# Cards of the sure tiles gathered by GpSimd in chunks of two, and routing steps of a fused decoder placed anew

## The edit

GpSimd itself gathers the sure tiles' cards, with an indirect transfer per tile whose row indices VectorE writes into a new tile `card_row`; two tiles make a chunk, and a gather of rows waits for its own chunk alone. SyncE's loop for them, and ScalarE's wait for all 40, are gone. In the order of step 16 the routing steps stand closer together on VectorE, and GpSimd has six of its 24 scattering steps there instead of in step 17. The order of the drain is written anew for GpSimd, ScalarE, TensorE and VectorE.

```diff
--- before.py
+++ after.py
@@ -228,6 +228,7 @@
         row_now = at_home("row_now", [1, E], I32)
         plan = at_home("plan", [1, 2, NJ], I32)
         f = at_home("plan_f", [P, 2, NJ])
+        card_row = at_home("card_row", [P, N_SURE], I32)
@@ -263,6 +264,7 @@
         added = sem("added")
         out_stored = sem("out_stored")
         PLAN_SURE, PLAN_LATE = 17, 18
+        CHUNK = 2
@@ -487,19 +489,15 @@
                 for e in range(E // 2):
                     load_weights(e)
 
-            def load_cards(i):
-
-                for lo, hi in (((0, N_FIRST), (NJ - N_OUT, NJ)), ((N_FIRST, NJ - N_OUT),))[i]:
-                    with sp.Fori(lo, hi) as j:
-                        row = sp.value_load(plan[0:1, 1, bass.ds(j, 1)], min_val=0, max_val=E * CAP)
-                        sp.dma_start(cards[:, bass.ds(j, 1)].rearrange("p o c -> p (o c)"), cards_dram[bass.ds(row, P), :]) \
-                          .then_inc(cards_in[i], 16)
+            def load_late_cards():
+
+                with sp.Fori(N_FIRST, NJ - N_OUT) as j:
+                    row = sp.value_load(plan[0:1, 1, bass.ds(j, 1)], min_val=0, max_val=E * CAP)
+                    sp.dma_start(cards[:, bass.ds(j, 1)].rearrange("p o c -> p (o c)"), cards_dram[bass.ds(row, P), :]) \
+                      .then_inc(cards_in[1], 16)
 
             def other_weights():
 
-                sp.wait_ge(plan_step, PLAN_SURE)
-                sp.wait_ge(carded, 16 * N_CARDS[0])
-                load_cards(0)
                 for e in range(E // 2):
                     announce(e)
                 after(sp, tL, "x_out", B, 0)
@@ -517,7 +515,7 @@
                     sp.dma_start(cards_dram[bass.ds(row, P), :], pads[:, :]).then_inc(padded, 16)
                 sp.wait_ge(plan_step, PLAN_SURE + PLAN_LATE)
                 sp.wait_ge(padded, 16 * (E + 1))
-                load_cards(1)
+                load_late_cards()
 
             def none():
                 return
@@ -626,10 +624,22 @@
                 return
                 yield
 
+            def sure_at(j):
+                return j if j < N_FIRST else j - (NJ - N_OUT) + N_FIRST
+
+            def sure_cards(c):
+
+                if c:
+                    pool.wait_ge(cards_in[0], 16 * CHUNK * c)
+                for k in range(CHUNK * c, CHUNK * (c + 1)):
+                    j = k if k < N_FIRST else k - N_FIRST + NJ - N_OUT
+                    pool.indirect_dma_start(cards[:, j, :], None, cards_dram[:, :],
+                                            bass.IndirectOffsetOnAxis(ap=card_row[:, k:k + 1], axis=0)).then_inc(cards_in[0], 16)
+
             def gather(j, q):
 
                 if j < N_FIRST or j >= NJ - N_OUT:
-                    pool.wait_ge(cards_in[0], 16 * N_SURE)
+                    pool.wait_ge(cards_in[0], 16 * CHUNK * (sure_at(j) // CHUNK + 1))
                 else:
                     pool.wait_ge(cards_in[1], 16 * N_LATE)
                 if j >= 2:
@@ -672,19 +682,28 @@
 
             def late():
 
-                pool.wait_ge(cards_in[0], 16 * N_SURE)
                 yield from scatter_cards(1)
 
             def tiles():
 
                 after(pool, tC1, "rows_out", GROUPS[0][1], 0)
                 after(pool, tC1, "stored", GROUPS[0][1], 0)
+                pool.wait_ge(carded, 16 * N_CARDS[0])
+                pool.wait_ge(plan_step, PLAN_SURE)
                 for j in range(4):
+                    if j % CHUNK == 0:
+                        sure_cards(j // CHUNK)
+                        yield
                     gather(j, j % 2)
                     yield
+                sure_cards(2)
+                yield
                 for j in range(N_DRAIN):
                     gather(j + 4, j % 2)
                     yield
+                    if (j + 3) * CHUNK < N_SURE:
+                        sure_cards(j + 3)
+                        yield
                     scatter(j, j % 2)
                     yield
 
@@ -933,7 +954,6 @@
 
             def tiles():
 
-                act.wait_ge(cards_in[0], 16 * N_SURE)
                 rows_sb(0, 0)
                 yield
                 for j in range(N_DRAIN):
@@ -1803,6 +1823,7 @@
                 yield from plan_link(dve.tensor_reduce(f[:, 1, lo:lo + n], of(val), AX_X, ALU.add))
                 yield from plan_link(dve.tensor_scalar(f[:, 1, lo:lo + n], f[:, 1, lo:lo + n], float(E * CAP), None, ALU.add))
                 if sure:
+                    dve.tensor_scalar(card_row[:, :], f[:, 1, 0:N_SURE], table("row"), None, ALU.add)
                     dve.tensor_copy(plan[:, :, 0:N_FIRST], f[0:1, :, 0:N_FIRST])
                     yield from plan_link(dve.tensor_copy(plan[:, :, NJ - N_OUT:NJ], f[0:1, :, N_FIRST:N_SURE]))
                 else:
@@ -1873,24 +1894,24 @@
 }
 DRAIN = {
     "SP": "dd",
-    "Pool": "dxdxdxxxxxxxdxxxxxxxxxxxxxxxxxxxxxppppppppxx",
-    "ScalarE": "dddxxddxxxddxxxxdxxdxxxxxdxdxpxxxxxxxxxxxxxxxxxxxxxxxxxxxxxxxxxxxxxx",
-    "TensorE": "dddxdxdxdxdxxdxdxxdxxdxdxxdxxdxxxxxdxdxxxxxxxxxxxxxxxxxxxxxxxxxxxxxxxxxxxxxxxxxxxxxxxxp",
-    "VectorE": "ddddddddxxddddxxddxxddxdddxxxdpppppppppppppxxpppppppppxxxxxxxxxxxxxxxxpppppppppppppppppppppppppppppp"
+    "Pool": "dxddxxxxxxxxxxxxdxxxxxxxxxxxxxxxxxxxxxxxxxxxxxxxxxppppppppxxx",
+    "ScalarE": "dddxddxxxddxxxdxxdxxxxdxxdxxpxxxxxxxxxxxxxxxxxxxxxxxxxxxxxxxxxxxxxxx",
+    "TensorE": "ddddxdxdxdxdxxdxdxxdxxdxdxxdxxxxxdxxdxxxxxxxxxxxxxxxxxxxxxxxxxxxxxxxxxxxxxxxxxxxxxxxxxp",
+    "VectorE": "ddddddddxddxddxxddxddxdddxxdxppxppppppppppppxxppppppppxxxxxxxxxxxxxxxxpppppppppppppppppppppppppppppp"
                "p",
 }
 ROUTE = {
     16: {
         "SP": "bbddDD",
-        "Pool": "dbcddbcbcbrrrrdrrbrrrDr",
-        "ScalarE": "brcbcdbdbdbbccddcbbccddbbdbdbddcDDD",
-        "TensorE": "dbdcbcbdcbdbdbcrdbbdcdcbbdcdbcdbdbcdbdbcbcdcdcbbDD",
-        "VectorE": "bbcrcrddrdrdrrrcrrbrbrbrbbrcrrddcrcrdrdrbcbrrbrbrbrcdrdrdrdrbbrbrbrcrrddrcrrbbrddcbbdddccbbbccccbbbb"
+        "Pool": "dbcddbcbcrrrrbrrrrrrdrrbrrrDr",
+        "ScalarE": "rbcbcdbdbdbbccddcbbccddbbdbdbddcDDD",
+        "TensorE": "dbdcbcbdcbrdbdbcdbbdcdcbbdcdbcdbdbcdbdbcbcdcdcbbDD",
+        "VectorE": "bbcrcrdrdrrdrrdrrrrrcrrbrrbrrbrbrbrrcrrdrdcrrcrdrdrrbcrbrrrbrbrbcddddbbbbcddcbbddcbbdddccbbbccccbbbb"
                    "bdbcbDDbbb",
     },
     17: {
         "SP": "ddDD",
-        "Pool": "drcrrdrdrcrcrrrrrrrrdD",
+        "Pool": "drcrrdrdrcrcrrdD",
         "ScalarE": "ccdddccddcccddddddcDDD",
         "TensorE": "ddccdcddcddcdcdcdcddcddccdcdcDD",
         "VectorE": "ccrrrdrdrdrrdrrcrrcrrddrcrcdrdrccddddcddcddcdddccccccdcDD",
```

## What the kernel has to compute

```python
E, H, I, K = (8, 256, 512, 2)
logits = jnp.einsum('bsh,eh->bse', x, router_w)
probs = jax.nn.softmax(logits, axis=-1)
weights, indices = jax.lax.top_k(probs, K)
weights = weights / (weights.sum(axis=-1, keepdims=True) + 1e-06)
h13 = jnp.einsum('bsh,ehi->bsei', x, w13)
gate, up = jnp.split(h13, 2, axis=-1)
h = jax.nn.silu(gate) * up
y = jnp.einsum('bsei,eih->bseh', h, w2)
y_sel = jnp.take_along_axis(y, indices[..., None], axis=2)
return (y_sel * weights[..., None]).sum(axis=2)
...
x = x + _L0_attn_ref(...)
x = x + _L0_xattn_ref(...)
x = x + _L0_ffn_ref(...)
x = x + _L1_attn_ref(...)
x = x + _L1_xattn_ref(...)
x = x + _L1_ffn_ref(_layernorm(x, axis=-1), router_w, w13, w2)
```

## The kernel as it stood

| | us |
|---|---|
| median of three runs | 1828.04 (1817.7 to 1831.29) |
| the profiled execution's own time | 1818.67 |
| its span | 1816.9 |
| TensorE busy in matmuls | 1576.3 (87%) |
| VectorE busy | 951.5 (52%) |
| ScalarE busy | 775.8 (43%) |
| GpSimd busy | 613.2 (34%) |

### One profiled run, no edit

The page is one execution under the profiler, slowest core; times in us unless marked ns, Lnnn a source line. Parts: engine busy times, 40 slices in busy tenths (PEclk is TensorE's granted clock), DMA queues, the critical chain, the costliest instruction groups (busy, mean ns, idle before and its releaser), DMA issues. The chain is left out here.

```text
span 1816.9 us, 31142 instructions
## 1 busy us (share of the span) xinstructions
PE 1576.3 (87%) x9786; PEld 1184.4 (65%) x9787; DVE 951.5 (52%) x2137; ACT 775.8 (43%) x1771; POOL 613.2 (34%) x894
## 2 busy tenths in 40 slices
PE   6688899999999999999999997867069889999995
PEld 5566687787787787787787885745046556565653
DVE  1245776776776776777777776653023312222221
ACT  3235356456466466466465463313023223333331
POOL 2112313313323323323224223284024544444442
PEclk9779999999999999999999998767579899999998
DMA  6311011111111111111111114010042142222224
GB/s 209 76 17 22 14 28 26 25 26 25 24 25 25 26 20 28 28 20 26 30 14 30 31 17 158 5 12 16 1 160 53 27 44 44 43 44 44 43 44 112
DMA packets 206602, 75.48 MB, mean 42 GB/s; under 512 B 170884, under 2 KB 201204, under 8 KB 204756
## 3 DMA queue, kind: packets, MB, share of 16 engines
q1 hardware_dynamic: 185920, 51.05, 12.5%
q0 software_dynamic: 15680, 18.69, 6.5%
q10 hardware_dynamic: 4948, 5.05, 0.8%
HBM read 47.56 MB, written 31.35 MB: 43 GB/s over the span
## 5 line engine op out<-in xcount | busy, mean ns | idle before, releaser
L1311 PE MATMUL ps<-w_experts,hT 128*128 x568 | 263.7, 606 | 4.2 <-issue 2.3
L606 POOL TENSOR_TENSOR s_C<-s_C,small_C 128x616 f32<-128x616 f32 x64 | 77.9, 1218 | 400.2 <-DVE small_C L1531 400.1
L1814 DVE SCALAR_TENSOR_TENSOR th<-th,ps 128x512 f32<-128x512 f32 x71 | 48.8, 688 | 291.5 <-ACT th L902 291.3
L1311 PEld LDWEIGHTS ps<-w_experts,hT 128*128 128x128 f32 x568 | 103.8, 193 | 113.2 <-issue 113.1
L790 ACT ACTIVATE s_C<-s_C 128x512 f32<-128x512 f32 x128 | 81.7, 638 | 158.2 <-POOL s_C L606 108.3
L638 POOL DMA_INDIRECT hin<-rows,cards x71 | 70.9, 999 | 222.0 <-DMA sum_scratch<-y,cards 133.2
L1332 PE MATMUL ps<-w_experts,innerT 128*128 x568 | 138.0, 387 | 8.5 <-ACT innerT L932 7.7
L1115 PEld LDWEIGHTS ps<-vmain_C,pT_C 128*128 128x128 f32 x1024 | 131.1, 199 | 18.6 <-ACT pT_C L798 9.2
L1115 PE MATMUL ps<-vmain_C,pT_C 128*128 128x34 f32 x1024 | 134.9, 278 | 6.6 <-ACT pT_C L798 6.5
L1100 PE MATMUL ps<-kbd_C,qT_C 64*128 64x308 f32 x512 | 107.7, 499 | 37.9 <-ACT qT_C L777 17.2
L1108 PE MATMUL ps<-tab,s_C 128*128 128x128 f32 x512 | 83.7, 288 | 58.2 <-ACT rest_C L791 52.9
(11 more groups left out here) (272 smaller groups left out, 3449.4 us busy)
## 6 DMA issues: line engine op xcount, KB each, us to landing
w_experts<-in_w SPq DMA_DIRECT2D x8, 1024.0 KB, 9.4
vw_A<-v_scratch SPq DMA_DIRECT2D x256, 22.0 KB, 1.8
w<-in_proj SPq DMA_DIRECT2D x4, 1024.0 KB, 8.0
x_A<-in_x SPq DMA_DIRECT2D x16, 256.0 KB, 2.7
v_scratch<-v_A SPq DMA_DIRECT2D x16, 256.0 KB, 2.2
kbd_C<-keys_of_context SPq DMA_DIRECT2D x256, 9.6 KB, 1.6
sum_scratch<-x_out_C SPq DMA_DIRECT2D x16, 256.0 KB, 2.2
rows<-h_C SPq DMA_DIRECT2D x16, 256.0 KB, 2.2
```

What stands on the lines that cost most here:

```text
L606: pool.tensor_tensor(t["s"][:, u % 2], t["s"][:, u % 2], mx.unsqueeze(2).broadcast_to([P, HH, SC]), ALU.subtract).then_inc(s["shift_p"], 1)
L1311: last = pe.matmul(gu[:, q, g], hT[:, q, k], w13(e, k, g), start=(k == 0), stop=(k == KD - 1))
```

## Expected

The prediction took TensorE to set the time for most of the span, except one wait around the first cards. Its terms, 49 - 5 + 6 + 3 = 53 us won, gave 1775 us, range 1756 to 1795 us.

## On the chip

Faster: a run takes 2.5% less time than it did.

The changed kernel takes 1780.7 us (median of four runs, 1773.42 to 1782.78) against 1827.05 us before (median of four runs, the three above and one more), a ratio of 0.9746 with a 95% interval of 0.9698 to 0.9794: 46.4 us less, by the interval 38 to 55 us. The profiled execution took 1773.42 us, span 1771.6 us.

What follows compares the result with a forecast made beforehand.

Steps and rivals of the forecast that it cites:

- The size of the pause: Around the first cards: the wait for all 40 card loads leaves the path, first row gather 46 to 51 us earlier, 49 us won.
- The price of a card gather: GpSimd's indirect card transfers: priced like the card scatters, 0.97 us and a gap of 0.30 us each.
- The charge for 40 gathers on GpSimd: Over seventeen tiles: 40 x 1.27 = 51 us of gathers, 2.5 us a tile, mostly hidden behind TensorE; 5 us charged.
- The order of the routing: Where GpSimd scatters cards from 1172.68 us, busy 12.53 of 15 us: starting earlier should be worth about 6 us.
- The clock behind the pause: After TensorE's pause at the first cards: less time at the low clock, about 3 us gained.
- The terms of 6 and 3 us: The two added gains: about 6 us from earlier card scatters, about 3 us from less time at the low clock.
- The main term: 49 us won by taking the wait for all 40 card loads off the path before the first gather of rows.

## Looking back

### Why the prediction was right in its main step and wrong in two small ones

The change replaced a wait for all 40 card tiles by a wait for two. Before, SyncE took 58.16 us to issue 40 loads, GpSimd's first gather of rows waited 58.65 us for all of them, a subtraction for the cross attention stood behind it on GpSimd (at 1326.89 us), and TensorE was idle for 52.92 us. The main cause of the measured 46.4 us is that this wait is gone: from C0's output of the 15th of 16 batches to the first gather of rows it took 76.13 us before and 27.97 us after, 48.16 us less.

- **The size of the pause, right.** The prediction counted 49 us won at the first gather, and 48.16 us was measured. It is the wait and not the engine: with GpSimd gathering all 40 cards in one block TensorE's pause was 43.13 us again and the kernel took 0.9903 of the time before, against 0.9746 in chunks of two. With SyncE loading them in chunks of four, and the order of the drain as in the changed kernel, the same stretch took 27.97 us again, and the kernel 0.9719 of the time before. In the changed kernel the subtraction also stands ahead of the first gather of rows, which no run tested alone; TensorE's matmuls ahead of its wait for rows end 5 us after they begin, so by this estimate that order could have filled about 5 us of the pause.
- **The price of a card gather, right.** The prediction priced it like a card scatter, 0.97 us and a gap of 0.30 us; measured were 0.95 us and 0.30 us. The Trainium skill (Perfetto Trace Analysis, "DMA Instruction — SWDGE (GPSIMD)") says that the profile's end of such an instruction is the end of writing its descriptors, not of moving the data. The trace agrees: the first gather of rows ends at 1277.82 us on GpSimd, and TensorE, which waits for it, begins at 1283.38 us. One detail of the count was off: of the 51 us for 40 gathers only 34 gathers fall in the seventeen tiles, at about 2.5 us a tile or 43 us; the other six stand ahead of them.
- **The charge for 40 gathers on GpSimd, right in kind.** The prediction let most of 51 us hide behind TensorE and charged 5 us. In the tiles with card gathers GpSimd issues back to back for 5.82 us a tile, and TensorE needs 5.82 us a tile, busy 60.00 of 60 us; next to nothing is lost there. Between the first gather of rows and the end the profiles with card gathers on GpSimd took 494.75 us (new order of the routing) and 488.64 us (old order), and with the loads on SyncE 487.37 us, so 1 to 7 us; the timed runs can't tell them apart, and whether it was 5 us stays open. With every card gathered twice a tile took 8.32 us, and 35 us were lost by the timed ratios (0.994 against 0.9746), most of what the change had won.
- **The order of the routing, wrong.** The prediction took GpSimd, busy 12.53 of 15 us while TensorE worked 7.91 us, for what held the stage up, and put 6 us on starting its scatters earlier. With the new order of the routing alone the kernel took 0.9996 of the time before (0.997 to 1.0021, so at most 5.5 us less), and the changed kernel with the old order put back took 0.9736, no more than with the new one (0.9746). GpSimd was busy there but not last: in the changed kernel it starts scattering at 1155.94 us in place of 1172.68, has its last scatter out at 1231.37 in place of 1247.15 us, and then waits 19.42 us for VectorE's statistics where it had waited 4.42 us.
- **The clock behind the pause, wrong.** The prediction added 3 us for less time at the low clock. Behind the pause nothing came back: from TensorE's first matmul there to the end it took 487.79 us before, and 488.51 us with SyncE loading in chunks of four, where the pause is gone and GpSimd gathers no cards (495.95 us in the changed kernel). The granted clock in the 20 us behind the first gather of rows was 0.69 before and 0.68 after. With the pause gone, TensorE was busy 25.17 of the 40 us from 1240 us on at a granted clock of 0.78, and the first 10 us behind the first gather of rows were at 0.50 in both kernels, so it came to the tiles at the lower clock without any pause. That the thin work of the streams' end is the reason was not tested. In the pause itself, from 1280 to 1320 us with TensorE idle, the granted clock was 0.50, the lower of the two levels of 1.2 and 2.4 GHz. The Trainium skill (TensorE: Matmul & The Clock Gate, "Part 1: The HAM clock gate") gives that low level as the state of an idle TensorE, and this trace agrees.

The forecast was 53 us less and 46.4 us were measured (38 to 55). The terms of 6 and 3 us that fell are more than the difference of 6.6 us, which lies inside the measurement's own interval; the other two alone, 49 - 5 = 44 us, come 2.4 us short of the measurement. The main term carried the forecast, and the range of 1756 to 1795 us was wide enough for two terms that were not there.

### What to carry to other kernels

A loop of small loads that all share one final count makes the first user wait for the last load; let the count be reached in chunks before looking for a faster engine to issue them, as here SyncE's own loads in chunks of four gave the same 48 us up to the first gather of rows. Work moved to an engine with idle time is free only up to the pace of the limiting engine: compare the sum of issue times in one round with the round of that engine. Here the sum just fitted at 5.82 us a tile, and the next 2.5 us came out in full. An engine that is 84% busy in a slow stretch, as GpSimd was while it scattered cards, need not be what holds it up; look at what it waits for when its own queue is done.

### What the runs showed of the hardware that was not expected

- Up to 9 us of the span is settled before the change acts, in identical code. The 13th batch's C0 output came between 1088.32 and 1097.30 us in seven profiles; already the first batch's came between 256.44 and 265.83 us, and from there to the 13th all seven agree within 2.2 us. The granted clock from 60 to 240 us was 0.89 in the two at 256.44 and 256.71 us, 0.86 and 0.88 in those at 259.95 and 259.66 us, and 0.82 to 0.83 in those at 264.73 to 265.83 us. A difference of 9 us (0.5%) between two single profiles of this kernel says nothing by itself. Taking off the start at the 13th batch is not enough either: in the five kernels with the new order of the routing the piece from the 13th to the 15th batch is the shorter the later it begins, from 164.81 us (begun at 1088.32 us) to 154.88 us (begun at 1096.26 us), and the 15th batch's output comes within 1248.88 to 1253.13 us. Cut at the 15th batch, the kernel with the new order alone took 565.36 us to the end and the kernel before 567.25 us, near the 1.2 us that the timed runs show.
- The last stretch varies too, by as much among kernels alike in it as between the two kinds: from the 13th scatter to the end 387.20 and 385.25 us without card gathers on GpSimd, and 390.01 and 385.84 us with them. So the question of what those gathers cost there was below what one profile can show.
